# AdaLN block with a sparse attention on 8 cores: VectorE's small steps, a second GpSimd sum, and the order around the second half's weights

## The edit

- The last four modulation sums, and the two steps that make the second shift and scale of them, move from VectorE's block of score products and softmax to behind the first residual. They read the silu row from a copy in SBUF, which ScalarE makes, and the first four go behind the second group's rests.
- The maximum of a half's two partial maxima is taken by a reduction into a third row of `smax` instead of by an elementwise maximum.
- The second half of a group's high part (`hT_last`) is VectorE's for all three groups; ScalarE's list is reordered around it.
- In the second half GpSimd also adds the products 8 and 11 (`presum(1, OUTER)`), and `attend` has 10 products there, with 8 near the end.
- `hold_clock` issues matmuls of zeros into banks that are free: two ahead of the first projection, five between the first and the second part of `attend` of the first piece; 18 warm-up matmuls, from 16.
- `project(2)` stands ahead of `h2_transposes(0)`; the own group's values both use bank pS[1]; the second score transposes come half a value block sooner.

```diff
@@ -70,8 +70,9 @@
-PV_ORDER = [[0, 8, 1, 2, 3, 9, 4, 5, 6, 11, 7], [0, 8, 1, 2, 9, 3, 4, 5, 6, 11, 7]]
+PV_ORDER = [[0, 8, 1, 2, 3, 9, 4, 5, 6, 11, 7], [0, 1, 2, 3, 9, 4, 5, 6, 8, 7]]
 PRESUMMED = [9, 10]
+OUTER = [8, 11]
 PV_V = list(range(NV))
@@ -83,7 +84,7 @@
 MC = 4 * HALVES
-WARM = 16
+WARM = 18
@@ -182,19 +184,19 @@
         KEY_BANKS = pA[2:4]
-        VALUE_BANKS = {OWNG: pS[::-1], 1: pA[0:2], 0: pA[0:2]}
+        VALUE_BANKS = {OWNG: [pS[1], pS[1]], 1: pA[0:2], 0: pA[0:2]}
         ld_x = [sem(f"ld_x{i}") for i in range(LN_FIRST)]
-        ld_c, ld_modT, ld_bias, circ_done, hi_own = (sem(n) for n in (
-            "ld_c", "ld_modT", "ld_bias", "circ_done", "hi_own"))
+        ld_c, ld_modT, ld_bias, circ_done, hi_last = (sem(n) for n in (
+            "ld_c", "ld_modT", "ld_bias", "circ_done", "hi_last"))
         ld_mod = [sem(f"ld_mod{n}") for n in range(2)]
         ld_score, ld_scaled, ld_ffn, stored = (sem(n) for n in ("ld_score", "ld_scaled", "ld_ffn", "stored"))
-        expc_done, silu_done, mod_full, modT_done, row_full = (sem(n) for n in (
-            "expc_done", "silu_done", "mod_full", "modT_done", "row_full"))
+        expc_done, silu_done, mod_full, modT_done, row_full, row_read = (sem(n) for n in (
+            "expc_done", "silu_done", "mod_full", "modT_done", "row_full", "row_read"))
         mcols_done, gcols_done, gates_full, gates_done, scaled_done, xb_done = (sem(n) for n in (
@@ -375,7 +373,7 @@
                 g = mcols[:, 0:2 * HALVES]
-                pool.wait_ge(mcols_done, MC)
+                pool.wait_ge(mcols_done, 2 * HALVES)
                 step(g_.tensor_scalar(ghalf[:, :], g, 0.0, 0.5, ALU.is_ge, ALU.subtract))
@@ -389,10 +387,10 @@
-            def presum(h):
-
-                near, far = (prod[h][k] for k in PRESUMMED)
-                pool.wait_ge(pvp_done, NP * h + PV_P.index(PRESUMMED[-1]) + 1)
+            def presum(h, pair):
+
+                near, far = (prod[h][k] for k in pair)
+                pool.wait_ge(pvp_done, NP * h + PV_P.index(pair[-1]) + 1)
                 g_.tensor_tensor(near[:, :], near[:, :], far[:, :], ALU.add).then_inc(presum_done, 1)
@@ -424,11 +422,12 @@
             pv_products(0, PV_P[:3])
-            presum(0)
+            presum(0, PRESUMMED)
             pv_products(0, PV_P[3:])
             pv_products(1, PV_P[:3])
-            presum(1)
+            presum(1, PRESUMMED)
             pv_products(1, PV_P[3:])
+            presum(1, OUTER)
             scale(wbase_sb[:, :, :], HALVES, 1)
@@ -453,19 +452,18 @@
-            def hT_part(g, last=HALVES):
+            def hT_part(g):
                 act.wait_ge(modT_done, 1)
-                for k in range(last):
-                    act.wait_ge(hT_full, HALVES * GROUPS.index(g) + k + 1)
-                    s.activation(hT_hi[:, k, g * CW:(g + 1) * CW], pT[k][:, :], ACT.Identity,
-                                 bias=modT[:, 0, 0, k:k + 1], scale=modT[:, 0, 1, k:k + 1]).then_inc(hi_done, 1)
+                act.wait_ge(hT_full, HALVES * GROUPS.index(g) + 1)
+                s.activation(hT_hi[:, 0, g * CW:(g + 1) * CW], pT[0][:, :], ACT.Identity,
+                             bias=modT[:, 0, 0, 0:1], scale=modT[:, 0, 1, 0:1]).then_inc(hi_done, 1)
-                if g == OWNG and k == HALVES - 1:
-                    act.wait_ge(hi_own, 1)
+                if k == HALVES - 1:
+                    act.wait_ge(hi_last, GROUPS.index(g) + 1)
                 s.activation(pT[k][:, :], pT[k][:, :], ACT.Identity,
@@ -474,6 +472,10 @@
                 s.activation(wqkv_hi[:, :, at], wqkv_sb[:, :, at], ACT.Copy).then_inc(whi_done, 1)
+
+            def silu_row_out():
+                act.wait_ge(row_full, 1)
+                s.activation(row_sb[:, :], silu_row, ACT.Copy).then_inc(row_read, 1)
@@ -538,23 +540,24 @@
             weights_hi(1)
-            hT_part(OWNG, 1)
+            hT_part(OWNG)
             hT_whole(OWNG, 0)
             weights_hi(2)
+            silu_row_out()
             normalise_own(2)
             hT_part(1)
-            for k in range(HALVES):
-                hT_whole(1, k)
+            hT_whole(1, 0)
+            hT_whole(1, 1)
+            values_out(2, 0)
             queries_biased()
-            values_out(2, 0)
             keys_out(1)
             hT_part(0)
-            for k in range(HALVES):
-                hT_whole(0, k)
+            hT_whole(0, 0)
+            hT_whole(0, 1)
             values_out(2, 1)
@@ -563,9 +566,9 @@
             scores_out(1)
+            exponentials(1)
             values_out(0, 0)
             values_out(0, 1)
-            exponentials(1)
             attention_out(0)
@@ -620,13 +623,13 @@
-            def own_hi():
+            def hT_last(g):
                 dve.wait_ge(modT_done, 1)
-                dve.wait_ge(hT_full, k + 1)
-                v.tensor_scalar(hT_hi[:, k, OWNG * CW:(OWNG + 1) * CW], pT[k][:, :], modT[:, 0, 1, k:k + 1],
-                                modT[:, 0, 0, k:k + 1], ALU.mult, ALU.add).then_inc(hi_own, 1)
+                dve.wait_ge(hT_full, HALVES * GROUPS.index(g) + k + 1)
+                v.tensor_scalar(hT_hi[:, k, g * CW:(g + 1) * CW], pT[k][:, :], modT[:, 0, 1, k:k + 1],
+                                modT[:, 0, 0, k:k + 1], ALU.mult, ALU.add).then_inc(hi_last, 1)
@@ -646,12 +649,12 @@
-            def modulation_sums(first, last):
-
-                dve.wait_ge(row_full, 1)
+            def modulation_sums(row, first, last):
+
+                dve.wait_ge(row_full if row is silu_row else row_read, 1)
                 dve.wait_ge(ld_modT, 16)
                 for c in range(first, last):
-                    v.scalar_tensor_tensor(wmodT_sb[:, c, :], wmodT_sb[:, c, :], 1.0, silu_row, ALU.mult,
+                    v.scalar_tensor_tensor(wmodT_sb[:, c, :], wmodT_sb[:, c, :], 1.0, row, ALU.mult,
                                            ALU.mult, accum_out=mcols[:, c:c + 1]).then_inc(mcols_done, 1)
@@ -674,14 +677,14 @@
                 across = pS[h][:, 256:512].rearrange("p (g o w h) -> p g o w h", g=G, o=4, w=2)[:, :, :, 0, :]
-                m0, m1 = (smax[h][:, i, :].rearrange("p (g h) -> p g h", h=HH) for i in range(2))
+                m0, m1, top = (smax[h][:, i, :].rearrange("p (g h) -> p g h", h=HH) for i in range(3))
                 v.tensor_reduce(m0, inside.rearrange("p g o h -> p g h o"), AX.X, ALU.max)
                 step(v.tensor_reduce(m1, across.rearrange("p g o h -> p g h o"), AX.X, ALU.max))
-                step(v.tensor_tensor(m0, m0, m1, ALU.max))
+                step(v.tensor_reduce(smax[h][:, 2, :], smax[h][:, 0:2, :].rearrange("p i g -> p g i"), AX.X, ALU.max))
                 for part, first, n in ((inside, 0, NV), (across, NV, NP)):
                         probs[h][:, first:first + n, :].rearrange("p o (g h) -> p g o h", h=HH), part,
-                        m0.unsqueeze(2).broadcast_to([P, G, n, HH]), ALU.subtract)
+                        top.unsqueeze(2).broadcast_to([P, G, n, HH]), ALU.subtract)
                 ins.then_inc(ssub_done, 1)
@@ -802,32 +805,35 @@
             shift_scale()
-            own_hi()
+            hT_last(OWNG)
             hT_rest(OWNG, 0)
             stats_slots(3)
-            modulation_sums(0, 3)
             normalise_slots(3)
-            for k in range(HALVES):
-                hT_rest(1, k)
-            modulation_sums(3, MC)
+            hT_last(1)
+            hT_rest(1, 0)
+            hT_rest(1, 1)
+            modulation_sums(silu_row, 0, 2 * HALVES)
             qk_products(0, 0, 2)
-            for k in range(HALVES):
-                hT_rest(0, k)
-            qk_products(0, 2, NV)
+            hT_last(0)
+            qk_products(0, 2, 4)
+            hT_rest(0, 0)
+            hT_rest(0, 1)
+            qk_products(0, 4, NV)
             qk_products(1, 0, NV)
             pv_products(0, PV_V[:1])
-            second_shift_scale()
             softmax_front(1)
             residual(0)
+            modulation_sums(row_sb[:, :], 2 * HALVES, MC)
+            second_shift_scale()
             second_norm(0)
@@ -855,6 +861,11 @@
+            def hold_clock(dst, n):
+
+                for _ in range(n):
+                    t_.matmul(dst[:, :], warm_sb[:, 0:P], warm_sb[:, :], start=True, stop=True)
+
             def column(dst, weights, rhs):
@@ -914,10 +925,10 @@
                     pe.wait_ge(lo_done, HALVES * GROUPS.index(g) + k + 1)
-                elif g == OWNG and k == HALVES - 1:
-                    pe.wait_ge(hi_own, 1)
+                elif k == HALVES - 1:
+                    pe.wait_ge(hi_last, GROUPS.index(g) + 1)
                 else:
-                    pe.wait_ge(hi_done, high_part(g, k))
+                    pe.wait_ge(hi_done, GROUPS.index(g) + 1)
@@ -960,7 +971,7 @@
                 if g == OWNG and n == 1:
-                    pe.wait_ge(mcols_done, MC)
+                    pe.wait_ge(val_read, VALS.index((OWNG, 0)) + 1)
                 elif g == 1:
@@ -979,7 +990,11 @@
```

(24 more changed lines are left out.)

## The program it belongs to

```
mod = silu(c) @ wmod                      # six rows of 256: sa, ca, ga, sb, cb, gb
ga, gb = sign(g) * max(|g|, 0.25)
h = layernorm(x) * (1 + ca) + sa          # x: 2 x 2048 x 256
q, k, v = h @ W_qkv + b_qkv               # 16 heads of 16
# each token attends to 12 distances: 0 and 1, 2, 4, ... 1024 (where they exist)
x = x + ga * (softmax(q k / 4, masked) v @ W_proj + b_proj)
h = layernorm(x) * (1 + cb) + sb
x = x + gb * (h @ base_W.T + base_b + shared low-rank term + top-2 of 6 routed low-rank terms)
```

## Where the time went without the edit

| what | value |
|---|---|
| time, median of 3 runs | 79.35 us (79.07 to 84.09) |
| profiled execution: time, and span of its slowest core | 78.88 us, 77.1 us (core 6) |
| spans of the 8 cores | 74.2 to 77.1 us |
| busy on the slowest core | PE 69.3, PEld 54.9, DVE 53.8, ACT 31.6, POOL 43.5 us |
| chain that ended last | PE 55%, DVE 21%, DMA 9%, ACT 6%, issue 3% |

### Its profile

One profiled execution on the slowest core, in us unless ns is written; L12 is line 12 of the kernel. 1 busy time (PEld: TensorE's weight loads), 2 busy tenths in 40 slices (PEclk: granted clock), 3 DMA queues, 4 the chain that ended last, 5 costly groups with the idle time before them and its releaser, 6 DMA issues.

```text
span 77.1 us, 1355 instructions; the slowest of 8 cores (74.2 to 77.1 us)
## 1 busy us (share of the span) xinstructions
PE 69.3 (90%) x476; PEld 54.9 (71%) x476; DVE 53.8 (70%) x155; ACT 31.6 (41%) x60; POOL 43.5 (56%) x61
## 2 busy tenths in 40 slices
PE   3996659999999999999999999599999999989950
PEld 1344547878887697456966999399988997869730
DVE  1076257993906958999696999999972535988840
ACT  1515079254999997603534405000040046182100
POOL 6046036696069989987299699699990310600000
PEclk9999985558999999999999999995699999999999
DMA  0868899998520000000000000000000000000034
GB/s 9 247 160 197 299 303 264 267 318 285 148 49 16 13 0 0 4 0 0 0 9 0 0 0 0 4 9 0 0 0 0 0 0 0 0 0 9 0 136 136
DMA packets 5257, 5.55 MB, mean 72 GB/s; under 512 B 1145, under 2 KB 4610, under 8 KB 5250
## 3 DMA queue, kind: packets, MB, share of 16 engines
q1 hardware_dynamic: 4962, 5.46, 23.9%
q10 hardware_dynamic: 288, 0.00, 0.2%
HBM read 4.93 MB, written 0.52 MB: 71 GB/s over the span
## 4 chain that ended last, share of the span: by engine, by line
PE 55%; DVE 21%; DMA 9%; ACT 6%; issue 3%; SPq 2%; POOLq 1%; POOL 0%; DVEq 0%
PE pA L929 10%; DMA wmod_sb<-in_wmod 9%; PE pQ L1036 8%; PE pQ L929 5%; PE pA L1048 4%; DVE prod L710 3%; DVE prod L668 3%; PE pA L1036 3%; PE pA L975 3%; PE pS L1014 3%; ACT hT_hi L462 3%; PE pS L998 3%; PE pQ L1079 2%; DVE ssum L690 2%; DVE smax L680 2%
## 5 line engine op out<-in xcount | busy, mean ns | idle before, releaser
L388 POOL TENSOR_TENSOR prod<-probs,vals 128x512 f32<-128x512 f32 x8 | 8.8, 1123 | 1.6 <-DVE probs L696 1.6
L1036 PE MATMUL pQ<-circ_sb,prod 128*128 128x128 f32 x66 | 9.4, 305 | 0.0
L710 DVE TENSOR_TENSOR prod<-pS,vals 128x512 f32<-128x512 f32 x15 | 9.1, 679 | 0.0
L1036 PEld LDWEIGHTS pQ<-circ_sb,prod 128*128 128x128 f32 x66 | 9.0, 164 | 0.1
L668 DVE TENSOR_TENSOR prod<-pQ,keys_own 128x512 f32<-128x512 f32 x14 | 8.5, 680 | 0.0
L326 POOL TENSOR_TENSOR vareps<-mv,lnc 128x2 f32<-128x2 f32 (+2 forms) x7 | 1.5, 208 | 11.2 <-DVE mv L599 11.2
L371 POOL TENSOR_TENSOR prod<-queriesT,keys_own 128x512 f32<-128x512 f32 (+1 forms) x5 | 5.8, 1183 | 3.1 <-ACT queriesT L445 3.1
L371 POOL TENSOR_TENSOR prod<-queriesT,keys_back 128x512 f32<-128x512 f32 (+1 forms) x6 | 7.1, 1203 | 0.4 <-ACT keys_back L445 0.4
L635 DVE TENSOR_TENSOR hT_lo<-pA,hT_hi 128x512 fp32r<-128x512 f32 x6 | 4.1, 690 | 4.5 <-ACT pA L469 4.5
L516 ACT ACTIVATE attnT<-pQ,bqkv_sb 128x256 f32<-128x256 f32 (+1 forms) x4 | 1.5, 417 | 12.9 <-PE pQ L1036 12.9
L596 DVE BATCH_NORM_STATS2 bn<-xs 128x6 f32<-128x256 f32 x12 | 4.3, 414 | 3.2 <-DMA xs<-in_x 3.2
(11 more groups left out here) (145 smaller groups left out, 171.7 us busy)
## 6 DMA issues: line engine op xcount, KB each, us to landing
xs<-in_x SPq DMA_DIRECT2D x2, 512.0 KB, 9.9
wmodT_sb<-in_wmodT SPq DMA_DIRECT2D x1, 1024.0 KB, 12.0
wqkv_sb<-in_wqkv SPq DMA_DIRECT2D x3, 256.0 KB, 7.7
xs<-in_x SPq DMA_DIRECT2D x2, 256.0 KB, 3.5
wmod_sb<-in_wmod SPq DMA_DIRECT2D x2, 256.0 KB, 5.6
wproj_sb<-in_wproj SPq DMA_DIRECT2D x1, 256.0 KB
wbase_sb<-in_wbase SPq DMA_DIRECT2D x1, 256.0 KB
out<-xhat SPq DMA_DIRECT2D x1, 256.0 KB, 2.0
```

The costliest lines, as they stand in the source:

```text
L388: g_.tensor_tensor(prod[h][k][:, :].rearrange("p (a d) -> p a d", d=DH), probs[h][:, k, :].unsqueeze(2).broadcast_to([P, PH, DH]), values_ ...
L710: v.tensor_tensor(prod[h][k][:, :].rearrange("p (a d) -> p a d", d=DH), pr.unsqueeze(2).broadcast_to([P, PH, DH]), values_at(h, k), ALU.mult)\
L1036: ins = t_.matmul(pW[i][:, (m * n + t) * P:(m * n + t + 1) * P], prod[h][k][:, at:at + P], place, start=(k == PV_ORDER[h][0] and t == 0 an ...
```

## On the chip

Faster: a run takes 3.6% less time than it did.

The changed kernel took 76.47 us (median; 76.28 to 76.47 in the undisturbed executions), against 79.07 to 79.36 us before: a ratio of 0.964, 95% interval 0.960 to 0.968.

A forecast was written before the change was run, and what follows sets the result against it. No single engine was taken to set the pace around the change. Gains of 1.2 + 0.2 + 0.5 + 0.2 = 2.1 us on 79.35, less 0.3 for warm-up and needless holding matmuls, gave 77.5 us, range 76.2 to 79.0.

The forecast's parts named there:

- The dip behind the wait: TensorE behind its 1.05 us wait for the second half's weights: holding matmuls keep the clock, slowest core gains 0.9 to 1.5 us.
- The five holding matmuls stand in a gap that exists anyway: First piece's attend, in TensorE's 1.05 us wait for VectorE: the five fill exactly this gap, 0 us for cores at full clock.
- About 1.8 us leave VectorE's chain: VectorE from 38.5 us to the second half's weights: two tiny steps of 1.03 and 1.02 us replaced or moved, about 1.8 us out.
- The early dip: The other clock dip, at the first projection: the two holding matmuls ahead of it may shorten it, counted at 0.2 us.
- Four attend matmuls fewer: TensorE's attend: the outer sum drops four matmuls, 4 x 0.118 = 0.47 us.
- The third projection ahead of the first normed transposes: The third projection's move, together with the relief of ScalarE, estimated to gain 0.2 us.
- The deferred sums fall into waits: VectorE: four deferred sums of some 0.35 us each fall into its waits.

## Review

### Why the prediction was right, and where it was not

**What moved the time.** The kernel is faster by 2.9 us (79.35 to 76.47) mainly because TensorE's granted clock no longer falls in the attention stage. Before, TensorE stood 1.05 us waiting for VectorE to scale the second half's probabilities; behind that, three of eight cores were granted 0.5 of full speed (1.2 GHz) for a few microseconds, and 30 `attend` matmuls took 5.0 to 5.1 us instead of 3.5. The time is that of the slowest core, and in the profiled execution that was such a core. The direct evidence: with nothing but five matmuls of zeros put into the wait of the kernel before, all eight cores took 3.47 us for those matmuls and the time was 76.6 to 76.7 us (that kernel without them took 77.5 us at best on the same chip, and 77.5 to 79.4 us over all chips). In the changed kernel no core dipped there. In the two profiled executions (78.88 and 76.47 us) the slowest core's span went from 77.1 to 74.8 us, by 2.3 us. Of that the dip in the attention is 1.66 us, and a second dip of the same core, ahead of the score masks, another 0.80. Everything else comes to nearly nothing: four attend matmuls fewer gave 0.44 us and other work up to the attention's end 0.79, while 0.78 was lost in the last stage, 0.44 by a later first projection and 0.16 behind TensorE's last matmuls. A core that had full clock before ended at 74.3 us both times. The Trainium skill's page "TensorE: Matmul & The Clock Gate" (Part 1, What's actually happening) says that a monitor sets the clock by how busy the array has been lately; the trace agrees in that full speed and half of it are the levels here, and in that filling the wait with matmuls of zeros kept the clock.

Point by point:

- *The dip behind the wait costs the slowest core 0.9 to 1.5 us, and the holding matmuls win it:* right that the dip goes when the wait is filled, and a little small: the stage shrank by 1.76 us, 1.66 of it the dip. In the changed kernel it was not the holding matmuls that won it, as the next point shows.
- *The five holding matmuls stand in a gap that exists anyway, so they cost nothing:* wrong for the changed kernel. Its shortened VectorE chain had already cut the wait to 0.31 us; without the five it took 75.66 us, none of 40 cores dipped behind that wait (by their spans; for six of them the trace shows it), and the stretch was 0.5 us shorter. Either cure is enough alone, and the change pays for both.
- *About 1.8 us leave VectorE's chain:* overestimated. From the first half's maximum to the second half's weights, the chain took 11.65 us before (38.52 to 50.17) and 10.99 after (37.49 to 48.48), 0.66 less. The maximum and the moved copy did lose their stalls, 0.81 and about 1 us, but the two scalings of the probabilities, once 0.56 us each, now run against a GpSimd addition and a GpSimd product and take 1.15 and 1.33 us.
- *The early dip, 0.2 us:* too small for this pair; it was 0.80 us of the slowest core before. With two warm-up matmuls fewer and without the two ahead of the first projection, 23 of 40 cores had a mean clock under 0.99; with them, on the same chip, 6 of 62. But a short early dip cost nothing there: core 0 before had one and ended at 74.3 us, with core 7, which had none.
- *Four attend matmuls fewer, 0.47 us:* right, 0.44.
- *The third projection ahead of the first normed transposes gains, with ScalarE's relief, 0.2 us:* this step failed, with the wrong sign. Before, the third projection ran while ScalarE copied the transposes; now TensorE waits 1.1 us for that copy. With the old order put back, second projection to end took 11.19 us instead of 11.98, and the kernel 75.11 us. A core that had full clock before (core 7) gains 0.66 us of TensorE's work, net of this loss, and starts its first projection 0.5 us later, where a load came later and two more warm-up matmuls stand; it ended at 74.3 us both times.
- *The deferred sums fall into waits:* right. The steps that use them end at 59.7 us, and so the first normed slots come some 0.3 us after their root was ready, at 60.4 us; the transposes of them do not run before 61.6 us.

The range of 76.2 to 79.0 us held 76.47, but the centre, 77.5, came from errors that partly cancelled: the two dips were valued at 1.4 us where they cost the slowest core 2.46 (1.66 and 0.80), and 0.35 us of early work was not counted, while the end lost 0.78 us where 0.2 had been expected as gain. So the range was hit partly by luck.

What stays open: how the remaining 0.35 us ahead of the score masks divides between VectorE's sums, which before waited 0.9 to 2.2 us for their weights ahead of a normalisation, and ScalarE's relief; no run took them apart. Nor is it shown why three of eight cores fell behind a wait of 1.05 us and five, with the same wait, did not. Two of the times above are single executions (75.66 and 75.11 us), on a chip on which the changed kernel was not timed; their verdicts rest on the stages of the traces and on the spans of the single cores.

### What to carry to other kernels

When the cores' spans differ and their clocks do too, look for the wait ahead of the fall on TensorE: here a wait of 0.8 to 1.05 us cost another 1.67 us behind it on about a quarter of the cores, and the slowest core decides. Close the wait or fill it, and after doing one, time the kernel without the other. Where another engine must copy TensorE's transposes before TensorE can use them, keep some independent matmuls between the two: moving one such block away exposed a wait of 1.1 us.

### What the runs showed that I had not expected

- A wait of 0.78 us was still followed by the fall on two of eight cores, one of 0.31 us on none of 40 (judged by their spans). What happens at lengths between was not tried.
- Small VectorE steps with two inputs in SBUF waited for GpSimd's running instruction. In the kernel before, the elementwise maximum of 32 numbers took 1.03 us, from 39.18 to 40.21, beside the GpSimd addition in the first line below, which ends at 40.16. In the other half it took 0.42 us, and it too ended just behind a GpSimd instruction (45.99 and 45.93). As a reduction it takes 0.22 us both times. The moved copy, with one input, did the same: its 1.02 us end at 44.94, a GpSimd product ends at 44.92. The Trainium skill's page "SBUF — State Buffer" (Who interferes with whom) states that a VectorE instruction with two SBUF inputs contends with a GpSimd instruction that reads SBUF, and that a reduction does not on trn2; the trace agrees with both. Speeding up the chain moved the stall rather than removing it: the scaling, with two SBUF inputs too, met a GpSimd product and took 1.33 us instead of 0.56.
- There was a second kind of slow core. Core 5 before had full clock and still ended at 75.3 us, 1.0 behind core 7. Its load for the first modulation sums came late (VectorE waited 2.2 us, on core 7 1.2), and the normalisation behind them, the second line below, ran into GpSimd's products, which began at 20.05 us: it took 4.38 us, on the other seven cores 1.38. In the changed kernel, where no sums stand ahead of it, it takes 1.38 us on all eight. This is read from the traces alone; no run tested it.

- ScalarE took up the first normed transposes 1.00 us after their start in the changed kernel and 1.02 with the old order put back, but 0.70 in the kernel before, with the same instructions on both sides. The profile's page counts one packet more (4 against 3) in one of its two instruction queues; whether this is the cause was not tested.

The two lines, from core 6 and from core 5 of the kernel before:

```profile
38.86 1.30 POOL L356 TENSOR_TENSOR xs<-xs,bproj_sb 128x512 f32<-128x512 f32 x1
```

```profile
19.66 4.38 DVE L604 TENSOR_SCALAR xhat<-xs,mv,rstd 128x256 f32<-128x256 f32 x4
```
